# Start-up loads reordered, squares given their own buffer, and two late LayerNorm tails moved

## The diff under test

Three things are done. The second half of the projection matrix is loaded ahead of the first half of the input weights. The squares of the input weights go to eight places of their own in the X1TB buffer instead of two places in the XSQ buffer, with new waits where X1TB is first used afterwards (the first copy into its lower half, the first load into its upper half). The LayerNorm of the last two chunks of phase A (i = 14, 15) is emitted later: their tails now stand between the gate products of phase B, after the first two SiLUs; the sum of squares of the last four chunks is taken by VectorE in the head instead of by ScalarE in the tail, and the normalisation of chunks 14 and 15 is applied by VectorE instead of ScalarE.

```diff
--- before.py
+++ after.py
@@ -182,9 +182,9 @@
                              xfm_h[:, 2048:4096])
         ev["ld_abrow"] = dma("gpsimd", "Lab", bfr(ABROW_O, 1024), xisr_h[:, :])
         ev["ld_projT"] = dma("gpsimd", "Lpj", bf(PROJT_O, 4096), projT_h[:, 0:4096])
-        ev["ld_iwT"] = dma("gpsimd", "Liw", bf(IWT_O, 4096), iwT_h[:, 0:4096])
         ev["ld_projT2"] = dma("gpsimd", "Lpj2", bf(PROJT_O + 4096, 4096),
                               projT_h[:, 4096:8192])
+        ev["ld_iwT"] = dma("gpsimd", "Liw", bf(IWT_O, 4096), iwT_h[:, 0:4096])
         ev["ld_iwT2"] = dma("gpsimd", "Liw2", bf(IWT_O + 4096, 4096),
                             iwT_h[:, 4096:8192])
         ev["ld_xfm", 1] = dma("gpsimd", xfsem(1), xfm_dst(1), xfm_src(1))
@@ -196,7 +196,7 @@
 
         def emit_xsq(t):
             if t >= 1:
-                em.wait("vector", "MM", ev.get(("mm_swones", DK - 1)) if t == 1 else ev["mm_ones", t - 1])
+                em.wait("vector", "MM", ev["mm_ones", t - 1])
             for h in range(2):
                 if t == 0:
                     em.wait("vector", "Lxf0" if h == 0 else "Lxf0b",
@@ -213,14 +213,10 @@
         def emit_iwsq(dk):
             em.wait("vector", "Liw" if dk < 4 else "Liw2",
                     ev["ld_iwT"] if dk < 4 else ev["ld_iwT2"])
-            if dk == 0:
-                em.wait("vector", "MM", ev["mm_ones", 0])
-            if dk >= 2:
-                em.wait("vector", "MM", ev["mm_swones", dk - 2])
             ev["gs_iwsq", dk] = em.inc(
                 "vector", "VE",
                 lambda e, dk=dk: e.tensor_tensor(
-                    bf(XSQ_O + (dk % 2) * 1024, 1024), bf(IWT_O + dk * 1024, 1024),
+                    bf(X1TB_O + dk * 1024, 1024), bf(IWT_O + dk * 1024, 1024),
                     bf(IWT_O + dk * 1024, 1024), OP.mult))
 
         ftmp = fa(FTMP_O, DK)
@@ -298,7 +294,8 @@
             for oh in range(2):
                 def f(e, dk=dk, oh=oh):
                     return e.matmul(P1[0:1, 1024 + oh * 512:1024 + oh * 512 + 512],
-                                    ones_col, bf(XSQ_O + (dk % 2) * 1024 + oh * 512, 512),
+                                    ones_col,
+                                    bf(X1TB_O + dk * 1024 + oh * 512, 512),
                                     start=(dk == 0), stop=(dk == DK - 1))
                 if oh == 1:
                     ev["mm_swones", dk] = em.inc("tensor", "MM", f)
@@ -362,16 +359,14 @@
             if phase == 0 and i >= 2:
                 em.wait("vector", "SE", ev["se_apply", i - 2])
             elif phase == 1:
-                em.wait("vector", "SE", ev["se_applyB", i - 2] if i >= 2
-                        else ev["se_apply", 4 * NT - 2 + i])
+                if i >= 2:
+                    em.wait("vector", "SE", ev["se_applyB", i - 2])
             tag_f = "psfree" if phase == 0 else "psfreeB"
             ev[tag_f, i] = em.inc("vector", "VE", lambda e, ps=ps, dv=dv, negS=negS:
                                   e.tensor_scalar(dv, ps, 1.0, 0.0, OP.mult, OP.add,
                                                   accum_out=negS))
             em.inc("vector", "VE", lambda e, negS=negS, negm=negm: e.tensor_scalar_mul(
                 negm, negS, -1.0 / 1024.0))
-            if phase == 0 and i >= 4 * NT - 4:
-                return
             if phase == 0 and i >= 4:
                 em.wait("vector", "MM", ev["mm_tr", i - 4])
             if phase == 1 and i >= 2:
@@ -388,24 +383,28 @@
             vv0 = em.inc("vector", "VE", lambda e, negm=negm, t2a=t2a: e.scalar_tensor_tensor(
                 t2a, negm, -1024.0, negm, OP.mult, OP.mult))
             em.wait("scalar", "VE", vv0)
-            if phase == 0 and i >= 4 * NT - 4:
-                em.wait("scalar", "MM", ev["mm_tr", i - 4])
-                em.inc("scalar", "SE", lambda e, dv=dv, s2=s2,
-                       out_ap=ln_out_ap(i, phase):
-                       e.activation(out_ap, dv, AF.Square, accum_out=s2))
             em.inc("scalar", "SE", lambda e, s2=s2, t2a=t2a, t2=t2: e.activation(
                 t2, s2, AF.Identity, bias=t2a))
             em.inc("scalar", "SE", lambda e, t2=t2, lc=lc: e.activation(
                 lc, t2, AF.Ln, bias=epsc, scale=1.0 / 1024.0))
             em.inc("scalar", "SE", lambda e, lc=lc, rc_=rc_: e.activation(
                 rc_, lc, AF.Exp, scale=-0.5))
-            em.inc("scalar", "SE", lambda e, negm=negm, rc_=rc_, nmrs=nmrs:
-                   e.activation(nmrs, negm, AF.Identity, scale=rc_[:, 0:1]))
+            nmrs_ev = em.inc(
+                "scalar", "SE", lambda e, negm=negm, rc_=rc_, nmrs=nmrs:
+                e.activation(nmrs, negm, AF.Identity, scale=rc_[:, 0:1]))
             tag_a = "se_apply" if phase == 0 else "se_applyB"
-            ev[tag_a, i] = em.inc(
-                "scalar", "SE",
-                lambda e, dv=dv, out_ap=out_ap, rc_=rc_, nmrs=nmrs: e.activation(
-                    out_ap, dv, AF.Identity, scale=rc_[:, 0:1], bias=nmrs))
+            if phase == 0 and i >= 4 * NT - 2:
+                ev["applyv", i] = True
+                em.wait("vector", "SE", nmrs_ev)
+                ev[tag_a, i] = em.inc(
+                    "vector", "VE",
+                    lambda e, dv=dv, out_ap=out_ap, rc_=rc_, nmrs=nmrs:
+                    e.tensor_scalar(out_ap, dv, rc_, nmrs, OP.mult, OP.add))
+            else:
+                ev[tag_a, i] = em.inc(
+                    "scalar", "SE",
+                    lambda e, dv=dv, out_ap=out_ap, rc_=rc_, nmrs=nmrs: e.activation(
+                        out_ap, dv, AF.Identity, scale=rc_[:, 0:1], bias=nmrs))
 
         def emit_ln(i, ps, out_ap, phase):
             emit_ln_head(i, ps, phase)
@@ -453,7 +452,8 @@
 
         def emit_tr(t, m):
             i = 4 * t + m
-            em.wait("tensor", "SE", ev["se_apply", i])
+            em.wait("tensor", "VE" if ev.get(("applyv", i)) else "SE",
+                    ev["se_apply", i])
             if i >= 1:
                 em.wait("tensor", "VE", ev["ve_evac", i - 1])
             for dk in range(DK):
@@ -466,6 +466,8 @@
                 else:
                     em.raw("tensor", lambda e, f=f: f(e))
             em.wait("vector", "MM", ev["mm_tr", i])
+            if i == 0:
+                em.wait("vector", "MM", ev["mm_swones", DK - 1])
             if m == 0:
                 em.wait("vector", "XSS", 16 * t)
             dst = BF[:, X1TB_O:X1TB_O + 4096].rearrange(
@@ -481,6 +483,7 @@
                     lambda e, t=t: e.dma_start(
                         x1s_h[:, t * 4096:(t + 1) * 4096], bf(X1TB_O, 4096)), 16)
                 if t == 0:
+                    em.wait("sync", "MM", ev["mm_swones", DK - 1])
                     em.wait("sync", "XSS", ev["xs_st", 0])
                     ev["xs_ld", 0] = em.inc(
                         "sync", "XSL",
@@ -521,9 +524,6 @@
                 emit_ln_tail(4 * (t - 1) + m,
                              bf(X1TOK_O + ((4 * (t - 1) + m) % 4) * 1024, 1024), phase=0)
             emit_mm2(t)
-        for m in (2, 3):
-            emit_ln_tail(4 * (NT - 1) + m,
-                         bf(X1TOK_O + ((4 * (NT - 1) + m) % 4) * 1024, 1024), phase=0)
         em.wait("gpsimd", "MM", ev["mm_z1", 4 * NT - 1])
         for j, reg in enumerate(WDT_R):
             ev["ld_wdT", j] = dma("gpsimd", "Lwd", bf(reg, 8192),
@@ -642,6 +642,9 @@
                 emit_x1_prefetch(pi)
             if pi == 0:
                 for hc in range(4):
+                    if hc >= 2:
+                        emit_ln_tail(4 * (NT - 1) + hc,
+                                     bf(X1TOK_O + hc * 1024, 1024), phase=0)
                     emit_tr(NT - 1, hc)
                     emit_gate(pi, hc, mm_only=True)
                     if hc < 2:
```

## The computation

```python
def _rfs(xw, ab, AB, gs):
    dot_products = jnp.einsum('...d,rd->...r', xw, ab[:, None] * gs)
    correction = (0.5 * jnp.sum(xw * xw, axis=-1))[..., None] * (ab * ab)
    return 1.0 / math.sqrt(NUM_RFS) * AB * jnp.exp(dot_products - correction)

weights = _rfs(input_weights, ab, AB, proj_matrix)     # ab = xis, AB = exp(xis)
feats = _rfs(x, ab, AB, proj_matrix)
attn = jnp.einsum('bsr,or->bso', feats, weights)
x = _layernorm(x + attn)
gate = jnp.einsum('bsd,hd->bsh', x, wg)                # int8 weights times 1/127
up = jnp.einsum('bsd,hd->bsh', x, wu)
x = _layernorm(x + jnp.einsum('bsh,dh->bsd', silu(gate) * up, wd))
```

## Where the time went without the edit

| | us |
|---|---|
| runs of the kernel before | 743.68 and 768.89, median 756.29 |
| profiled execution, its own time | 742.61 |
| span of the profiled core (slowest of 8) | 741.0 |
| spans of the 8 cores | 737.9 to 741.0 |
| PE busy | 697.5 (94%) |
| ACT busy | 201.7 (27%) |
| DVE busy | 177.8 (24%) |
| mean granted TensorE clock, core 0 | 0.989 |

### Its profile

One profiled execution on the slowest core, in us unless ns is written; L12 is line 12 of the kernel. 1 busy time (PEld: TensorE's weight loads), 2 busy tenths in 40 slices (PEclk: granted clock), 3 DMA queues, 4 the chain that ended last, 5 costly groups with the idle time before them and its releaser, 6 DMA issues.

```text
span 741.0 us, 8988 instructions; the slowest of 8 cores (737.9 to 741.0 us)
## 1 busy us (share of the span) xinstructions
PE 697.5 (94%) x3357; PEld 313.7 (42%) x3424; DVE 177.8 (24%) x319; ACT 201.7 (27%) x330; POOL 9.1 (1%) x21
## 2 busy tenths in 40 slices
PE   2889999999969999999999999999999999999994
PEld 0223444444434444444444444444444444444442
DVE  1030143444232112131312112231122132211222
ACT  1222245353561111034311104331110523111022
POOL 2000000000000000000000000000000000000000
PEclk9999999999998999999999999999999999999998
DMA  8990030591066000001200000120000010000011
GB/s 121 168 362 30 1 57 1 114 391 64 1 266 246 0 1 1 1 29 57 86 0 1 1 1 28 58 86 0 1 1 1 35 51 28 1 1 1 1 57 57
DMA packets 5835, 44.63 MB, mean 60 GB/s; under 512 B 800, under 2 KB 800, under 8 KB 3104
## 3 DMA queue, kind: packets, MB, share of 16 engines
q0 software_dynamic: 2192, 27.27, 13.3%
q1 hardware_dynamic: 3600, 16.78, 6.0%
HBM read 30.42 MB, written 12.58 MB: 58 GB/s over the span
## 4 chain that ended last, share of the span: by engine, by line
PE 91%; DMA 4%; ACT 2%; issue 1%; DVE 1%; POOL 0%; ACTq 0%; DVEq 0%; POOLq 0%
PE P L584 22%; PE pt L622 22%; PE P L677 22%; PE P L279 7%; PE P L429 7%; PE P L325 4%; DMA bfarena<-projT 4%; PE P L284 1%; PE P L683 1%; PE P L435 1%; PE pt L461 1%; PE P L693 1%; PE P L441 1%; PE pt L244 1%; PE P L332 1%
## 5 line engine op out<-in xcount | busy, mean ns | idle before, releaser
L584 PE MATMUL P<-bfarena 128*128 128x512 bf16 x752 | 182.7, 381 | 6.2 <-ACT bfarena L603 5.3
L622 PE MATMUL pt<-bfarena 128*128 128x512 bf16 x753 | 180.3, 379 | 0.8
L677 PE MATMUL P<-bfarena 128*128 128x512 bf16 x721 | 162.2, 379 | 0.9
L635 DVE SCALAR_TENSOR_TENSOR bfarena<-pt,bfarena 128x512 bf16<-128x512 f32 x96 | 66.4, 692 | 245.4 <-PE pt L622 236.3
L603 ACT ACTIVATE bfarena<-P 128x512 bf16<-128x512 f32 x96 | 57.3, 597 | 239.1 <-PE P L584 229.0
L584 PEld LDWEIGHTS P<-bfarena 128*128 128x128 bf16 x768 | 75.0, 98 | 97.9 <-issue 7.1
L622 PEld LDWEIGHTS pt<-bfarena 128*128 128x128 bf16 x768 | 74.9, 98 | 92.5
L677 PEld LDWEIGHTS P<-bfarena 128*128 128x128 bf16 x736 | 71.9, 98 | 88.7
L369 DVE TENSOR_SCALAR_CACHE_REDUCE bfarena<-P 128x1024 bf16<-128x1024 f32 x32 | 39.2, 1224 | 205.0 <-PE P L693 145.0
L279 PE MATMUL P<-bfarena 128*128 128x512 bf16 x249 | 63.3, 393 | 6.3 <-DMA bfarena<-projT 5.9
L396 ACT ACTIVATE f32arena<-f32arena 128x1 f32<-128x1 f32 x32 | 9.4, 295 | 166.2 <-DVE f32arena L388 165.0
(11 more groups left out here) (55 smaller groups left out, 232.7 us busy)
## 6 DMA issues: line engine op xcount, KB each, us to landing
out<-f32arena SPq DMA_DIRECT2D x16, 512.0 KB, 2.6
bfarena<-wgT POOLq DMA_DIRECT2D x1, 6144.0 KB, 53.1
bfarena<-wdT POOLq DMA_DIRECT2D x3, 2048.0 KB, 13.0
bfarena<-wuT POOLq DMA_DIRECT2D x1, 4608.0 KB, 27.2
x1s<-bfarena SPq DMA_DIRECT2D x4, 1024.0 KB, 4.2
bfarena<-x1s SPq DMA_DIRECT2D x4, 1024.0 KB, 7.0
bfarena<-xfm POOLq DMA_DIRECT2D x3, 1024.0 KB, 13.7
bfarena<-projT POOLq DMA_DIRECT2D x2, 1024.0 KB, 21.5
```

Of the source, the lines that this page charges most:

```text
L584: return e.matmul(pg, bf(WGT_O + dk * 3072 + hc * 128, 128), bf(xb1 + dk * 512, 512), start=(dk == 0), stop=(dk == DK - 1))
L622: return e.matmul(puj, bf(wu_off + hc * 128, 128), bf(xb1 + dk * 512, 512), start=(dk == 0), stop=(dk == DK - 1))
L635: "vector", "VE", lambda e, j=j, hc=hc, puj=puj: e.scalar_tensor_tensor(hact_ap(hc, 0, 512), puj, 1.0 / 16129.0, sg_ap(j), OP.mult, OP.mult))
L677: e.matmul(P1[:, base + oh * 512:base + oh * 512 + 512], hact_ap(hc, m * 128, 128), bf(reg + (hc % 8) * 1024 + oh * 512, 512), start=(hc = ...
```

## Timing with the edit

About level: a run takes 0.42% less time than it did.

Over 12 runs the changed kernel took a median of 740.04 us (739.18 to 741.33). The ratio to the kernel before is 0.9958, 95% interval [0.9946, 0.997]: 0.42% of about 743 us, a gain of 3.1 us. (The median of the kernel before over these runs, 766.52 us, holds disturbed executions; the ratio leaves them out.)

The account below looks back on a forecast made before the run. PE was taken to bound the kernel nearly everywhere (94% busy), leaving gains only at the start and between the phases. 742.6 - 6.3 - 0.5 gave about 736 us; predicted 736.5 us, range 731 to 745 us.

Parts of the forecast that it names:

- the start: From kernel start to the end of the column sums: earlier projection load and eight square buffers gain 6.3 us in all.
- the stretch between the phases: Between phases A and B: SiLUs moved ahead of the LayerNorm tails gain 0.5 us, between 2.5 gained and 2.5 lost.
- the earlier projection load: Middle of the first features: PE's 2.48 us wait and the slow group of eight matmuls behind it go, gaining 3.8 us.
- the eight places: Column sums at the start: squarings held only by iwT's second half, sums end near 42 instead of 48.3 us; 2.5 us.
- a wait of 5.28 us for the SiLU taken away: Between the phases: PE's 5.28 us wait for a SiLU behind both LayerNorm tails and a 1.28 us table load goes.
- a wait of some 4.5 us for chunk 14: Between the phases: chunk 14's tail begins only after the second SiLU, with a table load; PE waits some 4.5 us.
- a copy of chunk 12 that comes later: Between the phases: VectorE's added square delays the copy before tile 2's store and the copy waiting for it, about 1.2 us.
- one half-clock group on either side: Between the phases: after the new wait for chunk 14, PE runs at half clock again; no separate size given.
- the longer chain of table loads and hand-overs: Between the phases, strongest way to slower: moved tails' chain outlasts PE's old wait, losing 8 us, ending near 744 us; slower: 0.05.

## Afterwards

### Why the prediction was right in direction and wrong in size

The kernel was measured at 740.04 us, a gain of 0.42% or 3.1 us. The forecast was 736.5 us, from a sum of 742.6 - 6.3 for the start - 0.5 for the stretch between the phases, with a range of 731 to 745 us. Within 2% was the likeliest class and came true. The main cause of the outcome is that two effects of opposite sign were put together. The earlier projection load and the eight places for the squares of the weights, tried without the rest, gain 5.3 us (ratio 0.9929, against 6.3 us forecast). The LayerNorm part, tried without the rest, loses 2.4 us (ratio 1.0032, against 0.5 us gained in the forecast). The sum promised 6.8 us and 3.1 came: by these two runs some 2.9 us of the difference are the LayerNorm part and 1.0 the start. Inside the LayerNorm part, taking only the squares to VectorE gains 2.5 us (0.9967), while moving the last two tails behind the SiLUs costs more than that gains: the whole change is at 0.9958, and the same with the tails left in place and applied by ScalarE at 0.9902 (736.34 us), a difference of about 4.2 us. The intervals leave 2 to 6 us for it; with the old start the same pair of kernels is at 1.0032 and 0.9967, a difference of 4.8 us.

**The start, forecast at 6.3 us: right in mechanism, somewhat large.** The second half of the weights landed at 38 us as estimated, and the column sums ended near 42 us. The forecast had taken 3.8 us for the earlier projection load: the 2.48 us that PE waited in the middle of the features, and a group of eight matmuls at half clock behind it. With the load order alone the features of the weights begin 2.0 us earlier on the mean of the 8 cores. (The whole kernel's gain then was 3.3 us, with 2.0 to 4.5 us as its interval, so the time alone does not say that 3.8 was too much; the rows of the eight cores do.) The 3.8 us were read from core 0, the page's core, which waited 2.48 us and whose clock fell to half about 0.7 us after it went on; the eight matmuls took 3.0 us there, not the 3.4 that was read, and they and the next eight lost 1.6 us together. The eight cores waited 0.76 to 3.11 us, 1.8 on the mean, and only cores 0 and 2 had slow work behind the wait. Core 3 of the kernel before waited 1.97 us and ran the next eight matmuls in 1.91 us, at full clock:

```profile
30.67 1.91 PE L279 MATMUL P<-bfarena 128*128 128x512 bf16 x8 [1.97 <-DMA bfarena<-projT]
```

A gain on the slowest core counts only down to where the next core stands. The eight places were sized rightly: 2.5 us forecast (the 6.3 without the 3.8), 2.8 measured.

**Between the phases, forecast at a gain of 0.5 us: wrong in sign.** This is the step that failed. Here the last four chunks of phase A are transposed between the first gate products of phase B; chunk 12 comes first, and chunk 14 stands before the third gate product. The stretch from the first gate to the first up product grew from 17.9 to 19.7 us on the mean core. The parts of the chain had been foreseen: a wait of 5.28 us for the SiLU taken away, and in its place a wait of some 4.5 us for chunk 14 (4.36 measured, with a table load of 1.28 us in its chain) and a copy of chunk 12 that comes later, behind the store of the tile before (1.2 us forecast, 1.7 measured: VectorE made the copy 3.0 us after the transposes of chunk 12 began in the kernel before and 4.7 after). These terms nearly cancel, and what was left of them decided the sign. Before, on core 0, PE waited 1.51 us (copy), 0.66 us (chunk 14) and 5.28 us (SiLU):

```profile
213.92 0.61 PE L461 MATMUL pt<-bfarena 128*128 128x128 bf16 x8 [1.51 <-DVE bfarena L475]
...
216.93 0.61 PE L461 MATMUL pt<-bfarena 128*128 128x128 bf16 x8 [0.66 <-ACT bfarena L407]
```

After, on core 4, it waited 3.21 us (copy), 4.36 us (chunk 14) and 0.67 us (chunk 15). That is 7.45 us against 8.24 us on the two cores read, and 7.45 against 8.05 on the mean of all cores: 0.6 us lost in waits. The remaining 1.2 us of the loss is slow PE work, for which the forecast had counted one half-clock group on either side. In the kernel before, every core ran the third gate product slow (3.33 to 3.57 us) and none the second. After, four of the eight cores ran the second one slow too (2.90 and 3.33 us for the second and third on core 4, at a granted clock of 0.59 and 0.54 in the two stretches) and needed 19.8 to 20.7 us for the stretch; the four that ran the second at full clock and the third slow needed 18.9 to 19.2 us.

What the forecast missed most is that the parts of the LayerNorm change could be judged apart. With only the squares of the last four chunks taken from ScalarE to VectorE the stretch is 15.1 us, 2.8 shorter than before. Half of this is the first SiLU, which begins 1.4 us earlier after the first gate product (two squares of 1.25 us gone from ScalarE's chain, less 1.3 us by which the chain begins later behind VectorE's square). The other half is that on six of eight cores the slow gate product moves ahead of the SiLU wait, where PE had time to spare. Both need no move of the tails. The move then puts the tails behind a SiLU that itself waits for the second gate product, which stands behind the late copy. So chunk 14's chain started at 214.33 us, 9.3 us after the first gate product began, and with the tails left in place 3.2 us after it (209.25 against 206.02 us). The third gate product, counted from the first weight load of the first one, began after 12.6 to 14.1 us with the whole change and after 11.0 us on every core with the tails left in place.

The Trainium skill, page "ScalarE: Activation LUTs", section "Table sets: the hidden batching unit", says that functions are loaded as named sets and that changing to a function of another set needs a load; its section "Rules for kernel authors" advises to do all of one set before switching. The traces agree: with the tails late, ScalarE made three loads of 1.28 us around this stretch (before the first SiLU, before the Ln, before the third SiLU); with the tails ahead of the SiLUs it made one. Of the three only the one before the Ln (214.71 us on core 4) stood in PE's way; the first ran while PE waited for the copy, the third after the first up product had begun (227.76 against 224.85 us).

**What the range allowed.** The forecast named the longer chain of table loads and hand-overs as the strongest way to a slower time, with 8 us lost and an end near 744 us. It was the right mechanism; it cost some 4 us, and the squares' 2.5 us, which were not counted apart, hid more than half of it.

Still open: from the first up product to the end the kernels with eight places for the squares took 512.5 to 512.7 us on the mean core, and those with two places, the load order alone among them, 512.3 to 512.4. What these 0.1 to 0.4 us are was not tested. Nor was it settled why, in one kernel, some cores run the second gate product at full clock and others at half.

### What to carry to other kernels

Cost each part of a bundled change by itself, down to the next wait that it meets: here one part gained 2.5 us in the very stretch in which the next part lost more than that. Before moving work behind another engine's result, write down when that result comes, including the waits that feed it and the table loads on both sides. And when several cores run the same program, read a wait and its clock on all of them before taking the page's core for the gain.

### What the runs showed of the hardware

A wait's length alone did not tell whether the clock fell. Before, core 3 waited 1.97 us and core 4 waited 2.14 us and both went on at full clock; core 0 waited 2.48 us, went on at full clock and fell to half about 0.7 us later (granted 0.78 from 31.8 to 33.0 us, 0.50 from 33.0 to 35.0). But with the whole change core 3 waited 3.54 us and ran its next gate product at full clock, while core 6 of the same kernel waited 2.99 us and took 3.52 us for it:

```profile
210.22 0.61 PE L461 MATMUL pt<-bfarena 128*128 128x128 bf16 x8 [3.54 <-DVE bfarena L477]
210.67 1.91 PE L584 MATMUL P<-bfarena 128*128 128x512 bf16 x8
```

With the whole change except the move of the tails, core 5 waited 2.94 us and ran the product in 1.91 us, while with only the squares moved to VectorE core 7 waited 3.20 us and took 3.16 us. Slow work can also be cheap: on core 7 with only the squares moved, PE still waited 1.40 us for the SiLU behind the slow product, and the stretch was 14.8 us; cores 1 and 4 of the same kernel ran that product at full clock, waited 3.4 and 3.7 us, had the slow product behind it, and needed 16.3 us.

A change of table cost ScalarE about 1.4 us in all, with no further gap. With only the squares moved, on core 7, the apply ended at 220.25 us, the load ran from 220.33 to 221.61, and the SiLU began at 221.63. The Trainium skill, page "ScalarE: Activation LUTs", section "What ACT_TABLE_LOAD costs", gives about 1283 ns for the load, which these traces show (1.28 us), and about 1380 ns of drain on top, which they do not show here; the measurement decides, and the sums above use 1.28 us.
